# Router logits from four wide products and sixteen float32 transposes, with the expert weights spread ahead of the V projection

## The chip, the cores and the metric

The kernel runs on the 8 cores of one Trainium2 chip. The metric is the device time of the slowest core in microseconds (us), for one call. Each core has its own share of the work, and no core waits for another: core c takes batch element c // 2 and half of the heads (c % 2).

## The reference

One transformer layer on x of shape (4, 2048, 4096). An attention block and a mixture of low-rank experts read the same normalised input, and their results are multiplied:

```python
xn = _layernorm(x)
s = attention(xn)                  # 32 query heads, 16 KV heads, head size 128, causal, SCALE = 1/sqrt(32)
base = einsum('bsd,od->bso', xn, base_W)
logits = einsum('bsd,ed->bse', xn, router_W)         # 8 experts
probs = softmax(logits); top_vals, top_idx = top_k(probs, 2)
rw = top_vals / sum(top_vals)
w_dense = sum(one_hot(top_idx, 8) * rw[..., None])   # 8 weights for each token, 6 of them zero
mid = einsum('bsd,edr->bser', xn, lora_A) * w_dense[..., None]     # r = 16
ffn = base + 2 * einsum('bser,erd->bsd', mid, lora_B)
x = x + s * silu(ffn)
```

## The kernel before

Each core computes 2048 tokens (T) by 2048 output columns. The contraction runs over 4096 features in 32 chunks of 128 partitions (NCH). The kernel is written in phases, with one list of instructions for each engine (`Em.emit`). Letters name the lists: T is TensorE (PE), V is VectorE (DVE), S is ScalarE (ACT), P is GpSimd (POOL), Y is SyncE (SP). Each list is played in the order in which its instructions were emitted, with waits on semaphores; **the position of an emit between instructions of other engines means nothing, only the order within its own list does.** So an instruction at the head of a list holds back all that stands behind it on that engine.

- **Phase A** (L210 to L304). The transposed input xT is loaded in 32 chunks by POOL's queue, cast to bf16 on the way, into `xnT` (all of `arena`). ACT squares each chunk (L222) and PE sums both over the partitions with a stationary operand of one column (L229, L235). DVE and ACT make the mean and the inverse deviation of each token. Two float32 products with a single row of ones (L280, L284) spread them over the partitions, and DVE normalises `xnT` in place (L299, L302). Ahead of this SP's list holds small constants (L194) and four copies of the residual input from `xsel` to `out`, 4 MB each, from DRAM to DRAM (L199). The last DMAs of the kernel add to `out`.
- **Phase B** (L310 to L454). Q and K: 24 blocks of 128 outputs, in each four stretches of 512 tokens (`ts`), 32 matmuls each (L339). ACT evicts (L348), SP stores to DRAM. Then the **router** (L356 to L371): for each of 16 token blocks (`tc`) 32 matmuls whose stationary operand is 128 x 128 of `xnT` and whose moving operand is the 8 columns of the router's weights for that chunk; DVE copies each 128 x 8 result into `lgn` (L369). Then the **expert-weight chain** (L373 to L413): for each of 16 blocks ten small DVE operations and two ACT exponentials (L391, L394), each waiting for the one before, which leave the 8 weights of each token in `wd_sb`; semaphore `cw` counts the blocks. Then the loads of the low-rank matrices into `lA_sb` and `lB_sb` by POOL's queue (L418, L419) and the **V projection**: four blocks of 256 columns (`vog`), for each a weight load (L426, POOL) and 16 groups of 32 matmuls (L437) with one matmul for the bias (L443); ACT evicts each group from one of two PSUM banks, `pg0` and `pg1` (L448).
- **Phase C** (L456 to L549). First the **spreading of the expert weights** (L463 to L488): 16 transposes of `wd_sb` (L469), two DVE copies (L473), four matmuls that repeat each of the 8 rows 16 times (L481) and four DVE copies into `wdbig` (L485). Then the low-rank product (L497, 4 x 32 matmuls), masked with `wdbig` (L506), then the base product with weights loaded in 8 blocks (L520, L531), with the low-rank part added (L537), SiLU (L543) and a store.
- **Phase D** is the attention (L560 to L781).

Buffers share memory by hand: `rrow`, `rb_sb` and `mb_sb` of phase A and `lA_sb`, `lB_sb` of phase C lie in the same `vsb`; the two V weight buffers (`vwbuf`) cover the Q/K weight buffers.

Of the kernel before, what the change touches and what calls it, by code (L numbers as in the profile page):

```python
# [8 lines left out]
F32 = mybir.dt.float32  # L9
# [5 lines left out]
T = 2048  # L15
# [59 lines left out]
def build_program():  # L75
    nc = bass.Bass("TRN2", target_bir_lowering=False)

    xT = nc.dram_tensor("xT", [C, T], F32, kind="ExternalInput")
    xsel = nc.dram_tensor("xsel", [T, 2048], F32, kind="ExternalInput")
# [14 lines left out]
    oneri = nc.dram_tensor("oneri", [1, 128], F32, kind="ExternalInput")  # L94
    onerbi = nc.dram_tensor("onerbi", [1, 128], BF16, kind="ExternalInput")

# [11 lines left out]
    with ExitStack() as stack:  # L108
# [7 lines left out]
        rt_sb = en(nc.sbuf_tensor("rt_sb", [128, 256], BF16))  # L116
        idb = en(nc.sbuf_tensor("idb", [128, 128], BF16))
        mask_sb = en(nc.sbuf_tensor("mask_sb", [128, 128], BF16))
        repl_sb = en(nc.sbuf_tensor("repl_sb", [8, 128], BF16))
# [16 lines left out]
        xnT = arena  # L136
# [13 lines left out]

        rrow = vsb32[0:1, 0:2048]
        rb_sb = vsb[:, 4096:6144]
        mb_sb = vsb[:, 8192:10240]
# [28 lines left out]
        def acquire(name, scale=1):  # L182
            u = use.get(name, 0)
            use[name] = u + 1
            return ("f_" + name, scale * u)

        def fcnt(name):
            return ("f_" + name, em.c("f_" + name))

        em.emit("V", lambda E: nc.vector.memset(konst[:, 0:1], EXP_SHIFT), inc=("kon", 1))  # L190
        em.emit("V", lambda E: nc.vector.memset(konst[:, 1:2], EPS), inc=("kon", 1))
        for dst, src in [(bq_sb, bqT), (bk_sb, bkT), (idb, idbi), (mask_sb, maski),
                         (repl_sb, repli), (onec, oneci), (oner, oneri), (onerb, onerbi)]:
            em.emit("Y", lambda E, d=dst, sr=src: E.dma_start(d[:, :], sr[:, :]),  # L194
                    inc=("kload", 16))
        em.emit("P", lambda E: E.dma_start(bv_sb[:, :], bvr[:, :]), inc=("kloadp", 16))
        em.emit("P", lambda E: E.dma_start(rt_sb[:, :], rti[:, :]), inc=("kloadp", 16))
        for i in range(4):
            em.emit("Y", lambda E, i=i: E.dma_start(  # L199
                out[i * 512:(i + 1) * 512, :], xsel[i * 512:(i + 1) * 512, :]),  # L200
                inc=("dpre", 16))
        KL = em.c("kload")
# [106 lines left out]
        if "B" in PHASES:  # L309
            def wsrc(dram, blk, width):  # L310
                r = dram.rearrange("(c p) n -> p c n", p=128)
                return r[:, :, blk * width:(blk + 1) * width]

            ANRM = em.c("anrm")
            wld = {0: 0, 1: 0}
            for og in range(24):
# [9 lines left out]
                for ts in range(4):  # L326
# [6 lines left out]
                    for ch in range(NCH):  # L333
# [21 lines left out]
                        waits=[fcnt(pname)], inc=("f_qkst%d" % psl, 16))  # L355
            rt_base = {0: em.c("f_pav0"), 1: em.c("f_pav1")}  # L356
            for tc in range(16):
                psl = tc % 2
                pname = "pav%d" % psl
                pp = pav[psl]  # L360
                aq = acquire(pname)
                for ch in range(NCH):
                    em.emit("T", lambda E, pp=pp, ch=ch, tc=tc: nc.tensor.matmul(  # L363
                        pp[:, 0:8], xnT[:, ch * T + tc * 128: ch * T + tc * 128 + 128],
                        rt_sb[:, ch * 8:(ch + 1) * 8],
                        start=(ch == 0), stop=(ch == NCH - 1)),
                        waits=[aq] if ch == 0 else (),
                        inc=("clg", 1) if ch == NCH - 1 else None)
                em.emit("V", lambda E, pp=pp, tc=tc: nc.vector.tensor_copy(  # L369
                    lgn[:, tc * 8:(tc + 1) * 8], pp[:, 0:8]),  # L370
                    waits=[("clg", em.c("clg"))], inc=("f_" + pname, 1))  # L371

            for tc in range(16):  # L373
# [46 lines left out]
            BMM_QK = em.c("bmm")  # L420

            for vog in range(4):
# [33 lines left out]
        if "C" in PHASES:  # L456
# [5 lines left out]

            for half in range(2):  # L463
                pname = "pg%d" % half
                aq = acquire(pname)
                for i in range(8):
                    tc = half * 8 + i
                    w = [("cw", 16), aq] if i == 0 else ()
                    em.emit("T", lambda E, half=half, i=i, tc=tc: nc.tensor.transpose(  # L469
                        pgb[half][0:8, i * 128:(i + 1) * 128],  # L470
                        wd_sb[:, tc * 8:(tc + 1) * 8], idb[:, :]),
                        waits=w, inc=("ctr", 1))
                em.emit("V", lambda E, half=half: nc.vector.tensor_copy(  # L473
                    wdT_sb[:, half * 1024:(half + 1) * 1024], pgb[half][0:8, 0:1024]),
                    waits=[("ctr", em.c("ctr"))], inc=("f_" + pname, 1))
            WDT = [fcnt("pg0"), fcnt("pg1")]
            for ts in range(4):
                psl = ts % 2
                pname = "pav%d" % psl
                aq = acquire(pname)  # L480
                em.emit("T", lambda E, ts=ts, psl=psl: nc.tensor.matmul(  # L481
                    pav[psl][:, :], repl_sb[:, :], wdT_sb[:, ts * 512:(ts + 1) * 512],
                    start=True, stop=True),
                    waits=WDT + [aq] if ts == 0 else [aq], inc=("cwb", 1))
                em.emit("V", lambda E, ts=ts, psl=psl: nc.vector.tensor_copy(  # L485
                    wdbig[:, ts * 512:(ts + 1) * 512], pav[psl][:, :]),
                    waits=[("cwb", em.c("cwb"))], inc=("f_" + pname, 1))
            WDB = [fcnt("pav0"), fcnt("pav1")]  # L488

# [317 lines left out]
def _host_prep(inputs):  # L807
# [8 lines left out]

    ident = np.eye(128, dtype=ml_dtypes.bfloat16)
    masku = np.triu(np.ones((128, 128), np.float32)).astype(ml_dtypes.bfloat16)
    repl = np.zeros((8, 128), np.float32)
# [15 lines left out]
    for c in range(8):  # L835
# [15 lines left out]
            lAi=lA2, lBi=np.ascontiguousarray(lBf[:, qsel]).astype(np.float32),  # L851
            rti=rt2, idbi=ident, maski=masku, repli=repl,
            oneci=onec, oneri=oner, onerbi=onerb,
# [15 lines left out]
```

How the kernel before makes its waits and increments, by code:

```python
    def play(self, eng, E):  # L65
        for wl, fn, il in self.ops[eng]:
            for (h, v) in wl:
                E.wait_ge(h, v)
            if fn is not None:
                ins = fn(E)
                if il is not None:
                    ins.then_inc(*il)
```

## Time and profile before

| | |
|---|---|
| two runs | 2368.14 and 2370.90 us, median 2369.52 us |
| the profiled execution's own time | 2369.87 us |
| its span on the slowest core (core 0), first to last instruction | 2368.0 us |
| spans of all cores | 2351.9 to 2368.0 us |
| mean granted TensorE clock by core | 0.895 to 0.924 of full |
| busy in the span | PE 1846.6 us (78%), ACT 552.7, DVE 337.9, POOL 93.6 |
| on core 0: phase A's sums end | about 212 us |
| the last Q/K matmul, then the router | up to 996.8 us, then up to 1019.0 us |
| the V projection | 1018.8 to 1307.0 us |
| the base product | 1366.4 to about 1837 us, then attention to the end |

All times inside the span are of core 0. A granted clock of 1.0 is TensorE at 2.4 GHz and 0.5 is 1.2 GHz; a mean in between is a mix of the two. PE's weight loads (PEld) run beside its matmuls, and the end of a matmul is modelled, so the spacing of starts says more than the duration of one.

### The profile page before, as it was taken

What the parts mean: (1) busy time and instruction counts of PE and PEld (TensorE: products, weight loads), DVE (VectorE), ACT (ScalarE), POOL (GpSimd) and SP (SyncE); (2) the same over time, 40 slices, a digit from 0 to 9 for tenths busy, and PEclk for the clock granted to TensorE, in tenths of its full rate; (3) what the DMA queues carried; (4) which work ended last, traced back from release to release, by engine and by line L of the source; (5) the groups of instructions that cost most, each with busy time, mean ns of one, the idle gap of its engine ahead of it and who ended that gap; (6) DMA issues with size and microseconds to landing.
All of it is one profiled execution on the core that took longest, in us unless ns stands there. A gap on an engine that the chain in (4) does not pass through costs nothing.

```text
span 2368.0 us, 33865 instructions; the slowest of 8 cores (2351.9 to 2368.0 us)
## 1 busy us (share of the span) xinstructions
PE 1846.6 (78%) x13156; PEld 1166.1 (49%) x13156; DVE 337.9 (14%) x1058; ACT 552.7 (23%) x677; POOL 93.6 (4%) x92
## 2 busy tenths in 40 slices
PE   1054349999999999929999699999999547576773
PEld 0011014444444444527888288888888224343442
DVE  0002760000000000040000100000000445333223
ACT  0054000101010010001010011111111438587783
POOL 0011000000000000000000000000000000000000
PEclk6598569999999999959999899999999669898997
DMA  9999005455554444450330344344431464535124
GB/s 158 161 168 119 0 5 56 54 58 57 60 61 57 56 54 58 71 63 18 54 53 19 37 69 72 72 74 72 74 72 37 136 123 145 94 117 123 63 77 89
DMA packets 230861, 177.97 MB, mean 75 GB/s; under 512 B 123571, under 2 KB 218932, under 8 KB 226228
## 3 DMA queue, kind: packets, MB, share of 16 engines
q0 software_dynamic: 155408, 85.53, 31.0%
q1 hardware_dynamic: 72996, 73.51, 12.1%
q10 hardware_dynamic: 2304, 16.78, 2.0%
q8 instruction: 110, 1.80, 0.3%
q14 instruction: 43, 0.35, 0.1%
HBM read 194.20 MB, written 67.11 MB: 110 GB/s over the span
## 4 chain that ended last, share of the span: by engine, by line
PE 65%; DVE 9%; DMA 9%; ACT 8%; issue 4%; another core or an unknown queue 3%; SPq 0%; DVEq 0%; POOL 0%; ACTq 0%; POOLq 0%
PE pg L339 28%; PE pg L531 19%; PE pg L437 10%; ACT arena L729 7%; DMA arena<-xT 4%; DMA out<-arena 3%; PE pav L639 2%; DVE arena L302 2%; DVE arena L299 2%; DVE arena L770 2%; DVE arena L742 2%; PE psB L722 1%; PE pg L497 1%; DMA wstr<-bwT 1%
## 5 line engine op out<-in xcount | busy, mean ns | idle before, releaser
L339 PE MATMUL pg<-arena,wstr 128*128 128x512 bf16 x3072 | 677.1, 382 | 68.5 <-DVE arena L302 68.5
L339 PEld LDWEIGHTS pg<-arena,wstr 128*128 128x128 bf16 x3072 | 300.8, 98 | 445.9 <-issue 87.9
L531 PE MATMUL pg<-wstr,arena 128*128 128x256 bf16 x4096 | 463.2, 273 | 25.3 <-DMA wstr<-bwT 25.3
L531 PEld LDWEIGHTS pg<-wstr,arena 128*128 128x128 bf16 x4096 | 401.0, 98 | 73.9 <-issue 25.8
L437 PE MATMUL pg<-wstr,arena 128*128 128x256 bf16 x2048 | 239.0, 276 | 39.9 <-ACT vsb L448 39.9
L437 PEld LDWEIGHTS pg<-wstr,arena 128*128 128x128 bf16 x2048 | 196.8, 99 | 71.9 <-issue 40.1
L729 ACT ACTIVATE arena<-psB,konst 128x1024 bf16<-128x1024 f32 x160 | 178.1, 1113 | 113.8 <-PE psB L722 112.2
L729 ACT ACTIVATE arena<-psA,konst 128x1024 bf16<-128x1024 f32 x160 | 177.9, 1112 | 34.0 <-PE psA L722 30.3
L639 PE MATMUL pav<-vsb,arena 128*128 128x129 bf16 x960 | 83.1, 238 | 110.8 <-DVE arena L742 110.8
L348 ACT ACTIVATE vsb<-pg,bq_sb 128x512 bf16<-128x512 f32 x64 | 44.0, 687 | 504.0 <-PE pg L339 504.0
L722 PE MATMUL psA<-arena 128*128 128x512 bf16 x320 | 106.2, 416 | 57.0 <-ACT arena L729 29.7
L639 PEld LDWEIGHTS pav<-vsb,arena 128*128 128x128 bf16 x960 | 67.8, 106 | 158.2 <-issue 148.8
L543 ACT ACTIVATE vsb<-pg 128x256 f32<-128x256 f32 x128 | 49.0, 383 | 407.6 <-PE pg L537 366.7
L229 PE MATMUL psA<-arena,onec 128*1 128x512 bf16 x64 | 20.7, 407 | 145.3 <-ACT vsb L222 145.3
L722 PE MATMUL psB<-arena 128*128 128x512 bf16 x320 | 107.0, 419 | 10.1 <-ACT arena L729 8.4
L369 DVE COPY vsb<-pav 128x8 f32<-128x8 f32 x16 | 2.7, 167 | 678.7 <-PE pav L363 678.7
L639 PEld LDWEIGHTS pg<-vsb,arena 128*128 128x128 bf16 x1216 | 83.5, 102 | 29.5 <-issue 8.1
L639 PE MATMUL pg<-vsb,arena 128*128 128x129 bf16 x1216 | 93.3, 229 | 0.0
L222 ACT ACTIVATE vsb<-arena 128x2048 bf16<-128x2048 bf16 x32 | 61.1, 1909 | 137.3 <-DMA arena<-xT 110.2
L229 PEld LDWEIGHTS psA<-arena,onec 128*1 128x1 bf16 x64 | 3.8, 82 | 161.5 <-issue 161.5
L448 ACT ACTIVATE vsb<-pg 128x256 bf16<-128x256 f32 x64 | 24.4, 383 | 215.7 <-PE pg L443 204.0
L722 PEld LDWEIGHTS psA<-arena 128*128 128x128 bf16 x320 | 25.2, 103 | 98.2 <-issue 95.1
(80 smaller groups left out, 744.1 us busy)
## 6 DMA issues: line engine op xcount, KB each, us to landing
arena<-xT POOLq DMA_DIRECT2D x32, 512.0 KB, 11.9
wstr<-wqT POOLq DMA_DIRECT2D x16, 1024.0 KB, 17.5
wstr<-bwT POOLq DMA_DIRECT2D x8, 2048.0 KB, 20.3
gH<-vsb SPq DMA_DIRECT2D x128, 128.0 KB, 1.9
arena<-gH ACTq DMA_DIRECT2D x16, 1024.0 KB, 5.4
out<-arena POOLq DMA_DIRECT2D x16, 1024.0 KB, 14.7
Qs<-vsb SPq DMA_DIRECT2D x64, 128.0 KB, 2.0
wstr<-wkT POOLq DMA_DIRECT2D x8, 1024.0 KB, 14.1
```

What stands on the lines that cost most here:

```text
L222: em.emit("S", lambda E, b=b, c=c: nc.scalar.activation(sqb[b][:, :], xnT[:, c * T:(c + 1) * T], AF.Square), waits=w, inc=("asq", 1))
L299: em.emit("V", lambda E, c=c: nc.vector.tensor_mul(xnT[:, c * T:(c + 1) * T], xnT[:, c * T:(c + 1) * T], rb_sb[:, :]), waits=w, inc=("anrm ...
L302: em.emit("V", lambda E, c=c: nc.vector.tensor_add(xnT[:, c * T:(c + 1) * T], xnT[:, c * T:(c + 1) * T], mb_sb[:, :]), waits=[("anrm", em. ...
L339: em.emit("T", lambda E, pp=pp, sl=sl, ch=ch, ts=ts: nc.tensor.matmul(pp[:, :], wbuf[sl][:, ch * 128:(ch + 1) * 128], xnT[:, ch * T + ts * ...
L437: em.emit("T", lambda E, pp=pp, sl=sl, ch=ch, tc=tc: nc.tensor.matmul(pp[:, 0:256], xnT[:, ch * T + tc * 128: ch * T + tc * 128 + 128], vw ...
L531: em.emit("T", lambda E, pp=pp, sl=sl, ch=ch, tc=tc: nc.tensor.matmul(pp[:, 0:256], xnT[:, ch * T + tc * 128: ch * T + tc * 128 + 128], bw ...
L543: em.emit("S", lambda E, psl=psl, pp=pp: nc.scalar.activation(gstage[psl][:, :], pp[:, 0:256], AF.Silu), waits=[gw, aqs], inc=("f_" + pnam ...
L639: nc.tensor.matmul(pt[:, 0:129], wT[wsl][:, kc * 512 + qc * 128: kc * 512 + qc * 128 + 128], vslots[:, kc * 8 + i, :], start=(kc == 0), st ...
L722: nc.tensor.matmul(ps[:, uu * 512:(uu + 1) * 512], k_slot[ksl][:, kc * 128:(kc + 1) * 128], q_slot[qsl][:, :], start=True, stop=True),
L729: nc.scalar.activation(wT[wsl][:, kc0 * 512: kc0 * 512 + 1024], ps[:, 0:1024], AF.Exp, bias=konst[:, 0:1], scale=SCALE),
L742: em.emit("V", lambda E, wsl=wsl, off=off: nc.vector.tensor_mul(wT[wsl][:, off:off + 128], wT[wsl][:, off:off + 128], mask_sb[:, :]), wait ...
L770: em.emit("V", lambda E, qc=qc: nc.vector.tensor_mul(s_sb[:, qc * 2048:(qc + 1) * 2048], s_sb[:, qc * 2048:(qc + 1) * 2048], g_slot[qc][:, ...
```

## The change

Four edits, in the order of the code:

1. A float32 identity `idf` is loaded among the constants. The four copies from `xsel` to `out` are emitted after phase A's code instead of before it.
2. The router's product is turned round. For each of four stretches of 512 tokens, 32 matmuls have the router's 8 columns as stationary operand and 512 columns of `xnT` as moving operand; DVE copies each 8 x 512 result into `lgT_sb`, which lies in 8 partitions of `vsb` where `lA_sb` lies later. Sixteen float32 transposes bring `lgT_sb` into one PSUM bank, and one DVE copy fills `lgn`. The chain itself is as before, but waits for that copy.
3. The load of `lA_sb` waits for the transposes (`ctg` 16), since they read the memory that it fills.
4. The spreading of the expert weights stands ahead of the V projection.

```diff
@@ constants @@
-        for dst, src in [(bq_sb, bqT), (bk_sb, bkT), (idb, idbi), (mask_sb, maski),
+        for dst, src in [(bq_sb, bqT), (bk_sb, bkT), (idb, idbi), (idf, idfi),
+                         (mask_sb, maski),
                          (repl_sb, repli), (onec, oneci), (oner, oneri), (onerb, onerbi)]:
...
-        for i in range(4):
-            em.emit("Y", lambda E, i=i: E.dma_start(
-                out[i * 512:(i + 1) * 512, :], xsel[i * 512:(i + 1) * 512, :]),
-                inc=("dpre", 16))
@@ after phase A's code, at the head of phase B @@
+            for i in range(4):
+                em.emit("Y", lambda E, i=i: E.dma_start(
+                    out[i * 512:(i + 1) * 512, :], xsel[i * 512:(i + 1) * 512, :]),
+                    inc=("dpre", 16))
@@ router @@
+        lgT_sb = vsb32[0:8, 0:2048]
...
-            for tc in range(16):
-                psl = tc % 2
+            for ts in range(4):
+                psl = ts % 2
...
                 for ch in range(NCH):
-                    em.emit("T", lambda E, pp=pp, ch=ch, tc=tc: nc.tensor.matmul(
-                        pp[:, 0:8], xnT[:, ch * T + tc * 128: ch * T + tc * 128 + 128],
-                        rt_sb[:, ch * 8:(ch + 1) * 8],
+                    em.emit("T", lambda E, psl=psl, ch=ch, ts=ts: nc.tensor.matmul(
+                        pav[psl][0:8, :], rt_sb[:, ch * 8:(ch + 1) * 8],
+                        xnT[:, ch * T + ts * 512: ch * T + ts * 512 + 512],
...
-                em.emit("V", lambda E, pp=pp, tc=tc: nc.vector.tensor_copy(
-                    lgn[:, tc * 8:(tc + 1) * 8], pp[:, 0:8]),
+                em.emit("V", lambda E, psl=psl, ts=ts: nc.vector.tensor_copy(
+                    lgT_sb[:, ts * 512:(ts + 1) * 512], pav[psl][0:8, :]),
...
+            LGT = [("f_pav0", em.c("f_pav0")), ("f_pav1", em.c("f_pav1"))]
+            pname_tr = "pg0"
+            aq_tr = acquire(pname_tr)
+            for tc in range(16):
+                w = LGT + [aq_tr] if tc == 0 else ()
+                em.emit("T", lambda E, tc=tc: nc.tensor.transpose(
+                    pg[0][:, tc * 8:(tc + 1) * 8], lgT_sb[:, tc * 128:(tc + 1) * 128],
+                    idf[0:8, 0:8]),
+                    waits=w, inc=("ctg", 1))
+            em.emit("V", lambda E: nc.vector.tensor_copy(
+                lgn[:, :], pg[0][:, 0:128]),
+                waits=[("ctg", 16)], inc=("f_pg0", 1))
...
-                w = [("f_pav%d" % (tc % 2), rt_base[tc % 2] + tc // 2 + 1)]
+                w = [("f_pg0", em.c("f_pg0"))] if tc == 0 else []
@@ loads of the low-rank matrices @@
-            em.emit("P", lambda E: E.dma_start(lA_sb[:, :], lAi[:, :]), inc=("cld", 16))
+            em.emit("P", lambda E: E.dma_start(lA_sb[:, :], lAi[:, :]),
+                    waits=[("ctg", 16)], inc=("cld", 16))
```

The spreading of the expert weights (L463 to L488 of the kernel before) is the same text in its new place, just ahead of `for vog in range(4)`.

TensorE's list around the router, before; `pg` are the PSUM banks of the Q, K and V groups, `pav` those of the router:

```order
L339 MATMUL pg<-arena,wstr 128x512 x31
L363 MATMUL pav<-rt_sb,arena 128x8 [waits f_pav0]
L363 MATMUL pav<-rt_sb,arena 128x8 x31
L363 MATMUL pav<-rt_sb,arena 128x8 [waits f_pav1]
L363 MATMUL pav<-rt_sb,arena 128x8 x31
```

Such groups of 32 stand there sixteen times in all, and the first V matmul follows the last of them directly. TensorE's list around the router in the changed kernel, up to the first V groups; `idf` and `idb` are the float32 and the bf16 identity:

```order
L365 MATMUL pav<-arena,rt_sb 8x512 [waits f_pav1]
L365 MATMUL pav<-arena,rt_sb 8x512 x31
L379 MATMUL pg<-idf,vsb 128x8 [waits f_pav0,f_pav1,f_pg0]
L379 MATMUL pg<-idf,vsb 128x8 x15
L442 MATMUL pg<-idb,vsb 8x128 [waits cw,f_pg0]
L442 MATMUL pg<-idb,vsb 8x128 x7
L442 MATMUL pg<-idb,vsb 8x128 [waits cw,f_pg1]
L442 MATMUL pg<-idb,vsb 8x128 x7
L454 MATMUL pav<-vsb,repl_sb 128x512 [waits f_pg0,f_pg1,f_pav0]
L454 MATMUL pav<-vsb,repl_sb 128x512 [waits f_pav1]
L479 MATMUL pg<-wstr,arena 128x256 [waits bv0,f_pg0]
L479 MATMUL pg<-wstr,arena 128x256 x31
```

A wait for `cw`, the end of the chain, now stands on TensorE ahead of the V projection. The same engine at the end of the V projection, before:

```order
L437 MATMUL pg<-wstr,arena 128x256 x32
L443 MATMUL pg<-bv_sb,onerb 128x256
L469 MATMUL pg<-idb,vsb 8x128 x16
L481 MATMUL pav<-vsb,repl_sb 128x512 x4
L497 MATMUL pg<-arena,vsb 128x512 x128
```

And there in the changed kernel:

```order
L479 MATMUL pg<-wstr,arena 128x256 x32
L485 MATMUL pg<-bv_sb,onerb 128x256
L513 MATMUL pg<-arena,vsb 128x512 x128
```

The low-rank product now follows the last V group directly. POOL's list from the last Q/K weight load on, in the changed kernel; the rows before differ only in line numbers and in that L418 waits for nothing:

```order
L327 DMA wstr<-wkT 128x32x128 [waits bwu1]
L432 DMA vsb<-lAi 128x4096 [waits ctg]
L434 DMA vsb<-lBi 128x2048
L468 DMA wstr<-wvT 128x32x256 [waits bmm,bwu0,bwu1] x2
L468 DMA wstr<-wvT 128x32x256 [waits bvu0]
```

All loads of V weights stand behind the new wait. SP's list at its head, before and (second piece) changed:

```order
L194 DMA oner<-oneri 1x128
L194 DMA onerb<-onerbi 1x128
L199 DMA out<-xsel 64x16384 x4
L353 DMA Qs<-vsb 128x512 [waits f_pg0]
L353 DMA Qs<-vsb 128x512 [waits f_pg1]
```

```order
L198 DMA idb<-idbi 128x128
L198 DMA idf<-idfi 128x128
L198 DMA mask_sb<-maski 128x128
L198 DMA repl_sb<-repli 8x128
L198 DMA onec<-oneci 128x1
L198 DMA oner<-oneri 1x128
L198 DMA onerb<-onerbi 1x128
L315 DMA out<-xsel 64x16384 x4
L357 DMA Qs<-vsb 128x512 [waits f_pg0]
```

The four copies stand in the same place of SP's list, with one more constant ahead of them and no wait.

## Rows read from the trace of the kernel before

**Rows 1.** The page: busy time by engine; DMA's busy tenths in 40 slices of the span.

```profile
PE 1846.6 (78%) x13156; PEld 1166.1 (49%) x13156; DVE 337.9 (14%) x1058; ACT 552.7 (23%) x677; POOL 93.6 (4%) x92
...
DMA  9999005455554444450330344344431464535124
```

**Rows 2.** Chain of waits, 990 to 1080 us: start, length, what.

```profile
997.01 7.64 PE pav L363 x299
1004.65 5.08 issue
1009.72 3.52 PE pav L363 x126
1013.24 3.21 issue
```

**Rows 3.** Waits, 985 to 1100 us: total us, times, longest.

```profile
PE pg L437 <- ACT vsb L448: 39.9, 1, 39.9
```

**Rows 4.** Timeline, 985 to 1080 us: start, length, engine, line, tiles [idle before].

```profile
1019.14 0.16 DVE L376 TENSOR_REDUCE nm<-vsb 128x1 f32<-128x8 f32 x1
...
1022.23 0.15 DVE L376 TENSOR_REDUCE nm<-vsb 128x1 f32<-128x8 f32 x1
...
1024.31 3.67 PE L437 MATMUL pg<-wstr,arena 128*128 128x256 bf16 x32
...
1068.12 6.29 PE L437 MATMUL pg<-wstr,arena 128*128 128x256 bf16 x32 [39.93 <-ACT vsb L448]
...
1068.68 0.23 DVE L410 TENSOR_SCALAR vsb<-keep,inv 128x8 bf16<-128x8 f32 x1
...
1074.55 3.67 PE L437 MATMUL pg<-wstr,arena 128*128 128x256 bf16 x32
...
1078.36 1.81 PE L437 MATMUL pg<-wstr,arena 128*128 128x256 bf16 x15
```

**Rows 5.** Whole chain of waits: the Q/K product on TensorE.

```profile
337.99 659.01 PE pg L339 x3041
```

**Rows 6.** Windows: us, PE, PEld, DVE, ACT, POOL busy, PEclk, DMA share, GB/s.

```profile
0.00:190.00 190.00, 52.14 (x194) 16.07 (x195) 0.09 (x2) 49.01 (x26) 16.76 (x35) 0.72 0.99 162
189.00:212.00 23.00, 14.76 (x64) 4.91 (x64) 0.00 (x0) 13.97 (x8) 4.97 (x5) 1.00 1.06 155
340.00:997.00 657.00, 657.00 (x3044) 297.03 (x3042) 0.00 (x0) 64.58 (x94) 37.96 (x24) 1.00 0.50 57
1311.60:1315.80 4.20, 4.20 (x13) 1.54 (x13) 0.83 (x2) 0.00 (x0) 0.00 (x0) 0.61 0.02 4
```

**Rows 7.** Groups by line: busy us, mean ns of one.

```profile
L244 DVE COPY wstr<-psA 1x512 f32<-1x512 f32 x2 | 1.3, 674 | 211.2 <-PE pg L235 211.2
L653 DVE TENSOR_SCALAR arena<-pav,recip 128x128 f32<-128x128 f32 x128 | 44.9, 351 | 39.8 <-DVE recip L648 22.3 <-DMA out<-arena 17.5
L280 PEld LDWEIGHTS pg<-vsb,oner 1*128 1x128 f32 x8 | 2.0, 304 | 29.2 <-issue 29.2
```

**Rows 8.** Timeline of TensorE, 1305 to 1342 us.

```profile
1306.96 1.36 PE L469 MATMUL pg<-idb,vsb 128*8 128x128 bf16 x16
...
1311.57 29.49 PE L497 MATMUL pg<-arena,vsb 128*128 128x512 bf16 x128
```

**Rows 9.** DMA issues of the lines 418, 419 and 426: us to landing, min/median/max.

```profile
DMA to landing us min/median/max: 20.4/20.4/20.4
DMA to landing us min/median/max: 23.3/23.3/23.3
DMA to landing us min/median/max: 20.5/20.7/31.9
```

**Rows 10.** Timeline of phase A, 190 to 225 us.

```profile
192.60 0.59 PE L229 MATMUL psA<-arena,onec 128*1 128x512 bf16 x2 [0.97 <-ACT vsb L222]
...
193.03 0.59 PE L229 MATMUL psB<-arena,onec 128*1 128x512 bf16 x2
...
195.52 0.59 PE L229 MATMUL psA<-arena,onec 128*1 128x512 bf16 x2 [1.04 <-ACT vsb L222]
```

More of the change, by code:

```diff
@@ L94, in build_program @@
     oneri = nc.dram_tensor("oneri", [1, 128], F32, kind="ExternalInput")
+    idfi = nc.dram_tensor("idfi", [128, 128], F32, kind="ExternalInput")
     onerbi = nc.dram_tensor("onerbi", [1, 128], BF16, kind="ExternalInput")
@@ L117, in build_program @@
         idb = en(nc.sbuf_tensor("idb", [128, 128], BF16))
+        idf = en(nc.sbuf_tensor("idf", [128, 128], F32))
         mask_sb = en(nc.sbuf_tensor("mask_sb", [128, 128], BF16))
@@ L355, in build_program @@
                         waits=[fcnt(pname)], inc=("f_qkst%d" % psl, 16))
-            rt_base = {0: em.c("f_pav0"), 1: em.c("f_pav1")}
-            for tc in range(16):
-                psl = tc % 2
+            for ts in range(4):
+                psl = ts % 2
                 pname = "pav%d" % psl
-                pp = pav[psl]
                 aq = acquire(pname)
                 for ch in range(NCH):
-                    em.emit("T", lambda E, pp=pp, ch=ch, tc=tc: nc.tensor.matmul(
-                        pp[:, 0:8], xnT[:, ch * T + tc * 128: ch * T + tc * 128 + 128],
-                        rt_sb[:, ch * 8:(ch + 1) * 8],
+                    em.emit("T", lambda E, psl=psl, ch=ch, ts=ts: nc.tensor.matmul(
+                        pav[psl][0:8, :], rt_sb[:, ch * 8:(ch + 1) * 8],
+                        xnT[:, ch * T + ts * 512: ch * T + ts * 512 + 512],
                         start=(ch == 0), stop=(ch == NCH - 1)),
@@ L368, in build_program @@
                         inc=("clg", 1) if ch == NCH - 1 else None)
-                em.emit("V", lambda E, pp=pp, tc=tc: nc.vector.tensor_copy(
-                    lgn[:, tc * 8:(tc + 1) * 8], pp[:, 0:8]),
+                em.emit("V", lambda E, psl=psl, ts=ts: nc.vector.tensor_copy(
+                    lgT_sb[:, ts * 512:(ts + 1) * 512], pav[psl][0:8, :]),
                     waits=[("clg", em.c("clg"))], inc=("f_" + pname, 1))
+            LGT = [("f_pav0", em.c("f_pav0")), ("f_pav1", em.c("f_pav1"))]
[10 more added lines that the diff above has]
+                waits=[("ctg", 16)], inc=("f_pg0", 1))
+            rt_base = None
             for tc in range(16):
                 sl8 = lgn[:, tc * 8:(tc + 1) * 8]
-                w = [("f_pav%d" % (tc % 2), rt_base[tc % 2] + tc // 2 + 1)]
+                w = [("f_pg0", em.c("f_pg0"))] if tc == 0 else []
                 em.emit("V", lambda E, sl8=sl8, tc=tc: nc.vector.reduce_max(
@@ L416, in build_program @@
                         waits=[("cw", 16)], inc=("dbg", 16))
-            em.emit("P", lambda E: E.dma_start(lA_sb[:, :], lAi[:, :]), inc=("cld", 16))
+            em.emit("P", lambda E: E.dma_start(lA_sb[:, :], lAi[:, :]),
+                    waits=[("ctg", 16)], inc=("cld", 16))
             em.emit("P", lambda E: E.dma_start(lB_sb[:, :], lBi[:, :]), inc=("cld", 16))
             BMM_QK = em.c("bmm")
+            for half in range(2):
+                pname = "pg%d" % half
+                aq = acquire(pname)
+                for i in range(8):
+                    tc = half * 8 + i
+                    w = [("cw", 16), aq] if i == 0 else ()
+                    em.emit("T", lambda E, half=half, i=i, tc=tc: nc.tensor.transpose(
+                        pgb[half][0:8, i * 128:(i + 1) * 128],
+                        wd_sb[:, tc * 8:(tc + 1) * 8], idb[:, :]),
+                        waits=w, inc=("ctr", 1))
+                em.emit("V", lambda E, half=half: nc.vector.tensor_copy(
+                    wdT_sb[:, half * 1024:(half + 1) * 1024], pgb[half][0:8, 0:1024]),
+                    waits=[("ctr", em.c("ctr"))], inc=("f_" + pname, 1))
+            WDT = [fcnt("pg0"), fcnt("pg1")]
+            for ts in range(4):
+                psl = ts % 2
+                pname = "pav%d" % psl
+                aq = acquire(pname)
+                em.emit("T", lambda E, ts=ts, psl=psl: nc.tensor.matmul(
+                    pav[psl][:, :], repl_sb[:, :], wdT_sb[:, ts * 512:(ts + 1) * 512],
+                    start=True, stop=True),
+                    waits=WDT + [aq] if ts == 0 else [aq], inc=("cwb", 1))
+                em.emit("V", lambda E, ts=ts, psl=psl: nc.vector.tensor_copy(
+                    wdbig[:, ts * 512:(ts + 1) * 512], pav[psl][:, :]),
+                    waits=[("cwb", em.c("cwb"))], inc=("f_" + pname, 1))
+            WDB = [fcnt("pav0"), fcnt("pav1")]
             for vog in range(4):
@@ L461, in build_program @@
             CLD = em.c("cld")
[L463 to L488, printed above, removed]
             for ts in range(4):
@@ L817, in _host_prep @@
     ident = np.eye(128, dtype=ml_dtypes.bfloat16)
+    identf = np.eye(128, dtype=np.float32)
     masku = np.triu(np.ones((128, 128), np.float32)).astype(ml_dtypes.bfloat16)
@@ L851, in _host_prep @@
             lAi=lA2, lBi=np.ascontiguousarray(lBf[:, qsel]).astype(np.float32),
-            rti=rt2, idbi=ident, maski=masku, repli=repl,
+            rti=rt2, idbi=ident, idfi=identf, maski=masku, repli=repl,
             oneci=onec, oneri=oner, onerbi=onerb,
```

## The prediction

> **What bounds the kernel now.** I read the page first: TensorE is busy 78% of the span, no other engine over 23% [rows 1]. So the whole follows TensorE's list, and an edit costs or saves what it adds to or takes from that list and its waits. Then the chain of waits around the router, the waits of that stretch and the timeline, since a wait there hides what stands in parallel with it. The reader is to see three things.
>
> First, the router before takes less than its 512 matmuls suggest. Its first 299 end within 7.64 us, 26 ns for each; two stops of 5.08 and 3.21 us, in which TensorE waited for nothing that the profile shows, are the rest [rows 2]. From 997.0 us to the chain's start at 1019.1 us [rows 2, 4] it is 22.0 us and a handing-over of 0.1.
>
> Second, TensorE already stands still behind the expert-weight chain. The chain runs from 1019.14 us to 1068.91 us, 49.8 us, one block of ten DVE steps every 3.09 us (1022.23 - 1019.14) [rows 4]. Two V groups are computed beside it. Then both banks are full, and ACT's eviction stands behind the chain's exponentials in ACT's list: TensorE waits 39.9 us for that eviction [rows 3]. So the chain is on the path before as after; all that it covers now is these two groups.
>
> Third, a V group takes 3.81 us at the full clock (1074.55 to 1078.36), but the first after the standstill 6.43 us (1068.12 to 1074.55), that is 2.62 us more [rows 4].
>
> **The change part by part**, as differences on TensorE's path.
>
> *Router: +5.7 us.* 512 matmuls of 8 columns become 128 of 512 columns. The price of one is the Q/K product's: 3041 in 659.01 us are 216.7 ns each [rows 5], so 128 take 27.7 us instead of 22.0. A matmul costs by its moving columns, and 128 x 512 are sixteen times 512 x 8. The clock stays up, since it is 1.00 through the Q/K product, and also where phase A has stationary operands of one column only and short pauses [rows 6]; there the spacing is 0.43 us for two, 215 ns each [rows 10]. The two stops I take as gone: 256 instructions in 27.7 us instead of 1024 in 14.
>
> The Trainium skill ("TensorE: Matmul & The Clock Gate", Back-to-back issue gap) gives about 131 ns for each 512-column matmul in a real stream. By that the router would take an estimated 16.8 us and the sum would be 10.9 us less. The trace disagrees with 216.7 ns [rows 5], and I go by the trace; it is a rival below.
>
> *From the last router matmul to the start of the chain: +6.2 us.* Before, the chain starts 0.1 us behind it. Now come the last DVE copy of 8 x 512, 0.67 us by the copy of 1 x 512 [rows 7], then the sixteen float32 transposes, one DVE copy of 128 x 128 float32, 0.35 us [rows 7], and three handings-over between engines at some 0.1 to 0.25 us, say 0.4 us. The trace has no float32 transpose. From below: a weight load and an 8-column matmul in bf16 take 26 ns in the old router [rows 2], so 0.4 us for sixteen. From above: a float32 weight load of 128 columns takes 304 ns at the lower clock, and the trace shows two records for each float32 product (8 for four) [rows 7]; were each transpose two such loads with nothing overlapped, sixteen would take 9.7 us. I take one load each, 16 x 0.304 = 4.9 us, the row that is nearest by shape. Sum 0.67 + 4.9 + 0.35 + 0.4 less 0.1 = 6.2 us.
>
> On this the skill has two rules that pull apart. "FP8 and Floating Point Precision", TensorE Precision Notes, has true float32 at four passes; "TensorE: Matmul & The Clock Gate", Terms, says that transpose mode is four times faster for float32. The first would put the transposes near my upper end, the second near the lower. No run here shows which.
>
> *Chain: as long as before, 49.8 us.* It starts 11.9 us later, at 1031.0 us, and ends at 1080.8 us.
>
> *Spreading of the expert weights, now between chain and V: 6.8 us.* Before it stood between V and the low-rank product and took 4.6 us, from 1306.96 to 1311.57 us [rows 8]. Now TensorE comes out of a pause of some 50 us, and after one of 39.9 us it was at the lower clock [rows 4]. At worst the transposes' 1.36 us double and the products' four 0.2 us more each: +2.2 us. I take that; the lower end is 4.6.
>
> *V projection.* Before: two groups beside the chain, then from 1068.12 us 62 groups, 2.62 + 62 x 3.81 = 238.8 us, to 1306.96. Now 64 groups, and all of them behind the chain: 2.6 + 243.8 = 246.4 us. I keep the whole slow first group: the few matmuls of the spreading don't hold the clock, as the low-rank product shows, which begins right behind them at 0.61 [rows 6]. Start 1080.8 + 0.1 + 6.8 = 1087.7 us, end 1334.1 us.
>
> *Low-rank product: -1.8 us.* It follows the V groups without a pause, at the full clock: 128 x 216.7 = 27.7 us instead of 29.5 [rows 8]. End 1334.1 + 27.7 = 1361.8 us against 1341.1 us. **From there on all is as before, 20.7 us later.**
>
> *Loads behind the new wait: nothing, with 11 us of cover.* The low-rank matrices were loaded during the Q/K product; now their load waits for the transposes, and with it, in the same list, the first two V weight loads, which used to run under the router. Issued at 1030.6 us, the low-rank pair lands after 23.3 us and a V load after 20.7 more, had they to run one after the other [rows 9]: 1075 us plus some 2 us to issue, against 1087.7 us when the first V matmul wants them. Were the V load at its slowest (31.9 us, two together), it would land about at that time, a microsecond late at worst. The chain is this cover; with a chain 15 us shorter the loads would be next.
>
> *Copies to `out` and the identity: nothing.* SP's list has the copies in the same place, without a wait; they are issued one small DMA later, some 0.4 us. The DMA engines are at 0.99 or above through that stage [rows 6], so order changes nothing in what must pass before the last chunk.
>
> Sum: the profiled execution's 2369.87 us plus 20.7 are 2390.6; the median of the runs is 0.35 us lower. **Forecast: 2390 us, 0.9% slower.**
>
> **The rivals.**
>
> *The copies really leave phase A (faster).* Phase A waits for the input, with the DMA engines full for the first four slices [rows 1], and the four copies take their part. Late in it chunks pass every 2.92 us (192.60 to 195.52) [rows 10]; 32 at that pace are 93 us, and with the first load the stage would end some 105 us before its 212 us. The time would be 2390 - 105 = 2285 us. It holds only if something stands between the constants and the copies in SP's list, or the DMA queues serve the inputs first and the copies after them. Nothing stands there, and the copies' 0.4 us is little against a stage of 200 us: against it. 3 in 100.
>
> *The router overlaps better (less slow).* Eight stationary columns load faster than 128, and consecutive matmuls might run closer. At the old router's length the time would be 2390 - 5.7 = 2384 us. Phase A with one column shows 215 ns all the same [rows 10]. 4 in 100. The skill's 131 ns would be this case.
>
> *The clock falls in the router.* With 8 of 128 columns in use, at the pace of half the clock (433 ns) 128 matmuls take 55.4 us, 27.7 us more: 2418 us. The 1.00 of phase A with one column speaks against it [rows 6], its 0.72 while waiting for data [rows 6] a little for it. 4 in 100.
>
> *The V weights come late.* If the low-rank pair and two V loads, all eight cores at once, take 55 us and more instead of the 44 of my sum, V starts up to 10 us later: 2400 us. For it: those landings were never seen four deep. 6 in 100.
>
> **How the numbers follow.** The forecast has 83 in 100. Its own bounds: transposes 4.5 us less or 4.8 more, spreading 2.2 less, first group 2.6 less, loads 1 more: 2381 to 2396. With the pacing of other stages, a few microseconds, and the late loads, I give 2377 to 2402. What can be told from no change is about 2%, or 47 us: below 2322 or above 2417. Only the first rival lies below, 3 in 100; the clock rival lies on the upper bound, half of its 4 and a little for two cases together make 3; within 2% are 94.
>
> **What would show it.** In the profile after: 128 router matmuls spaced 216 ns, about 28 us, clock near 1.00; the copy into `lgn` at about 1031 us; the wait of TensorE for the chain now at the transposes of `wd_sb`, about 50 us long, and none for ACT's eviction; 64 V groups from about 1087 us; the low-rank product in 27.7 us; `out<-xsel` still issued in the first 10 us. The prediction is wrong if the sixteen transposes take over 10 us, if the V projection waits for its weights, or if phase A's sums end elsewhere than at 212 us.

## The result, and the profile after

The changed kernel takes 2387.88 us in the median of 11 runs, against 2371.24 us for the kernel before (10 runs). The ratio is 1.0075 (95% interval 1.0064 to 1.0086), 17.8 us slower by that ratio. The forecast was 2390 us (2377 to 2402), 20.7 us slower. Ratios leave out runs in which a whole die was slowed by a lower clock, so they are not quite those of the medians.

The page of the changed kernel, on its slowest core:

```profile
span 2386.1 us, 33085 instructions; the slowest of 8 cores (2367.6 to 2386.1 us)
...
PE 1850.9 (78%) x12788; PEld 1161.0 (49%) x12788; DVE 340.0 (14%) x1047; ACT 552.7 (23%) x677; POOL 93.8 (4%) x92
```

There are 368 fewer matmuls on TensorE, and no less busy time [rows 1]; the two pages are of different cores, 6 and 0. What moved is to be read from the stage. All times below are of core 0 unless said otherwise, as in the rows of before. This is the timeline from the router to the first V groups (start, length, engine, line, tiles, idle before it):

```profile
997.12 27.79 PE L365 MATMUL pav<-arena,rt_sb 128*8 128x512 bf16 x128
...
1025.01 0.68 DVE L371 COPY vsb<-pav 8x512 f32<-8x512 f32 x1 [6.23 <-PE pav L365]
...
1025.94 1.12 PE L379 MATMUL pg<-idf,vsb 8*128 8x8 f32 x16 [1.04 <-DVE vsb L371]
1027.17 0.29 DVE L383 COPY vsb<-pg 128x128 f32<-128x128 f32 x1 [1.48 <-PE pg L379]
1027.64 0.55 POOL L432 DMA_DIRECT2D vsb<-lAi  x1 [83.33 <-PE pg L379]
1027.66 0.16 DVE L390 TENSOR_REDUCE nm<-vsb 128x1 f32<-128x8 f32 x1 [0.20 <-DVE vsb L383]
...
1028.71 3.39 POOL L468 DMA_DIRECT2D wstr<-wvT  x2
...
1078.57 0.23 DVE L424 TENSOR_SCALAR vsb<-keep,inv 128x8 bf16<-128x8 f32 x1
...
1079.05 1.86 PE L442 MATMUL pg<-idb,vsb 128*8 128x128 bf16 x16 [51.99 <-DVE vsb L424]
...
1084.59 6.41 PE L479 MATMUL pg<-wstr,arena 128*128 128x256 bf16 x32
...
1091.14 3.67 PE L479 MATMUL pg<-wstr,arena 128*128 128x256 bf16 x32
```

The reader is to see one column of work where there were two [rows 4]: router, copy, transposes, copy, chain, spreading, V, each behind the last. TensorE now stands still for 52.0 us for DVE's last result, where it stood still for 39.9 us for an eviction on ACT [rows 3]. The V groups next to the chain are gone. The waits of the same stretch (us in total, times, longest) say it in two lines:

```profile
POOL vsb L432 <- PE pg L379: 83.3, 1, 83.3
...
PE pg L442 <- DVE vsb L424: 52.0, 1, 52.0
```

POOL's 83.3 us are the new wait at the head of the weight loads (before, POOL waited 52.3 us for the end of the Q/K product there). It held nothing up: no V matmul waits for `wstr`. And the end of the V projection:

```profile
1327.36 3.67 PE L479 MATMUL pg<-wstr,arena 128*128 128x256 bf16 x32
1330.95 0.28 PE L485 MATMUL pg<-bv_sb,onerb 1*128 1x256 bf16 x1
1331.17 27.80 PE L513 MATMUL pg<-arena,vsb 128*128 128x512 bf16 x128
```

The low-rank product ends at 1358.97 us against 1341.06 [rows 8], 17.9 us later on core 0. That is the size of the measured loss. In the means of the eight cores the low-rank product ends 18.8 us later, the base product starts 18.8 us later (1382.3 against 1363.5 us) and the span is 19.4 us longer, all within the ratio's interval (15 to 20 us), so nothing after this stage is seen to take part. (A single core misleads here: on core 0 alone the base product starts 14.5 us later, since the wait for its first weights differs by some 5 us between cores.)

The copies are where they were, issued at 5.11 us instead of 4.36:

```profile
5.11 2.65 SPq L315 DMA_DIRECT2D out<-xsel  x4
```

### The profile page after: what moved, and what is told of

Read it like the earlier page. It is cut to its first block, busy times and chain, and to the rows that moved or that the text cites. A ratio compares the mean times of both kernels' runs of the same rounds, so it can differ in the third digit from the quotient of the medians.

```text
span 2386.1 us, 33085 instructions; the slowest of 8 cores (2367.6 to 2386.1 us)
## 1 busy us (share of the span) xinstructions
PE 1850.9 (78%) x12788; PEld 1161.0 (49%) x12788; DVE 340.0 (14%) x1047; ACT 552.7 (23%) x677; POOL 93.8 (4%) x92
## 4 chain that ended last, share of the span: by engine, by line
PE 65%; DVE 9%; DMA 9%; ACT 7%; another core or an unknown queue 4%; issue 4%; DVEq 0%; SPq 0%; POOL 0%; ACTq 0%; POOLq 0%
PE pg L343 28%; PE pg L547 19%; PE pg L479 10%; ACT arena L745 7%; DMA arena<-xT 4%; DMA out<-arena 3%; PE pav L655 2%; DVE arena L302 2%; DVE arena L299 2%; DVE arena L786 2%; DVE arena L758 1%; PE psB L738 1%; PE pg L513 1%; PE pav L365 1%
```

## The experiments

Ratios are to the kernel before, run in the same job. To compare traces of different jobs, I also take **the stage**: from the start of the last Q/K matmul to the start of the last low-rank matmul. Before it is 344.0, 344.2 and 343.5 us on cores 0, 4 and 7 (996.63 to 1340.67 on core 0). In the changed kernel it is 361.8, 361.7 and 361.9: 17.9 us more on average. The mean of all eight cores is 343.3 before (341.6 to 344.2) and 361.7 after (361.6 to 361.9), 18.4 us more. The comparisons below go by these means.

### The spreading moved alone

```diff
 (the kernel before; L463 to L488 moved, router unchanged)
             BMM_QK = em.c("bmm")
+            for half in range(2):
...
+            WDB = [fcnt("pav0"), fcnt("pav1")]
             for vog in range(4):
```

> Edit 4 alone: the kernel before, with the spreading of the expert weights moved ahead of the V projection; the router stays as it was. Theory (what covered the chain is lost): the chain still ends at 1068.9 us, the spreading takes 5.6 us there at the lower clock, then 64 V groups instead of 62 stand behind the chain, and the low-rank product runs in 27.8 instead of 29.5 us: its end moves by 7.9 us, ratio to before 1.0033. Rival A (all of the loss is the turned router, the move only shifts work): ratio 1.000. Rival B (all of the loss is the wait for the chain at the head of TensorE's list): 18 us, ratio 1.0075.

Measured: 2379.78 us, ratio 1.0038 (1.0023 to 1.0054). The stage is 353.1, 351.7 and 351.8 us on the three cores and 351.4 in the mean of eight, 8.1 us more than before. TensorE's timeline on core 4:

```profile
1068.67 1.86 PE L427 MATMUL pg<-idb,vsb 128*8 128x128 bf16 x16 [50.26 <-DVE vsb L410]
...
1074.20 6.30 PE L463 MATMUL pg<-wstr,arena 128*128 128x256 bf16 x32
```

The wait for the chain is 50.26 us instead of 39.9 [rows 3], since two groups no longer stand beside it, and 5.5 us of spreading come on top before V starts. The interval holds the expected 1.0033 and excludes both rivals.

### The router turned alone

```diff
 (the changed kernel)
-            (the spreading, L434 to L461, ahead of for vog)
+            (the same text behind the V projection, as in the kernel before)
```

> The changed kernel with the spreading back behind the V projection: turned router, float32 transposes, waiting load. Theory: the chain starts at 1027.7 us and ends at 1078.8 us, and the third V group waits for ACT until about 1078 us as it did until 1068.1: 9.8 us more, ratio to before 1.0042; with the edit of the other run it adds up to the 17.9 us of both. Rival (late weights): the first V weights, issued behind the transposes, land so late that the first two groups end after the chain; then V's third group starts later than 1080 us and the ratio is over 1.005.

Measured: 2381.28 us, ratio 1.0053 (1.0027 to 1.0079). The stage is 352.3 us on each of the three cores and 353.1 in the mean of eight (352.3 to 354.0), 9.7 us more than before. Its timeline of TensorE on core 0:

```profile
1057.08 6.00 PE L453 MATMUL pg<-wstr,arena 128*128 128x256 bf16 x32 [28.31 <-DMA wstr<-wvT]
...
1063.22 3.67 PE L453 MATMUL pg<-wstr,arena 128*128 128x256 bf16 x32
...
1079.71 4.95 PE L453 MATMUL pg<-wstr,arena 128*128 128x256 bf16 x32 [12.61 <-ACT vsb L464]
```

Here the late weights can be seen: with V's first group free to start, it waits 28.3 us for them. They come at 1057 us, the two groups end by 1067 us, and TensorE still waits 12.6 us for ACT's eviction behind the chain; on the other cores it is 12.3 to 16.3 us. So the late load costs nothing, as the theory said, and this trace gives the cover by measurement: 12 to 16 us with two V groups beside the chain. The ratio itself, 1.0053 with a wide interval, doesn't tell the two theories apart; the start of the third group does (1079.71, with a Q/K product that ended 1.9 us later than before: 9.7 us more on core 0, 10.0 in the mean of eight, against the expected 9.8).

The two parts are 8.1 and 9.7 us of stage, 17.8 together, against 18.4 for both. By ratio it is 0.0038 + 0.0053 against 0.0075. They add up within what the runs vary.

### The logits in other memory, the load without its wait

```diff
-        lgT_sb = vsb32[0:8, 0:2048]
+        lgT_sb = vsb32[0:8, 3072:5120]
...
             em.emit("P", lambda E: E.dma_start(lA_sb[:, :], lAi[:, :]),
-                    waits=[("ctg", 16)], inc=("cld", 16))
+                    inc=("cld", 16))
```

> The changed kernel with the transposed logits in memory that nothing loads into, so the load of the low-rank matrices waits for nothing and POOL issues it during the Q/K product, and the V loads at the router's start. Theory: the changed kernel's chain takes 51.1 us instead of 49.8 because three DVE operations are stretched to up to 1.3 us while POOL issues its loads at 1028 to 1032 us; here they are not, the chain takes 49.8 us and the whole 1.3 us less than the changed kernel, ratio to before 1.0070. Rival (the stretches are chance, or come from the transfers and not from issuing): long DVE operations of over 1 us are in the chain again and it takes 51 us. For both: no 10 us are gained by the earlier loads, since the chain covers them.

Measured: 2387.22 us, ratio 1.0072 (1.0053 to 1.0090). First DVE in the changed kernel, while POOL issues at 1028 to 1032 us:

```profile
1030.00 0.41 DVE L417 TENSOR_SCALAR keep<-vsb,trow 128x8 f32<-128x8 f32 x1
1030.52 0.17 DVE L421 TENSOR_TENSOR keep<-keep,vsb 128x8 f32<-128x8 f32 x1
1030.79 1.31 DVE L424 TENSOR_SCALAR vsb<-keep,inv 128x8 bf16<-128x8 f32 x1
1030.93 1.17 DVE L390 TENSOR_REDUCE nm<-vsb 128x1 f32<-128x8 f32 x1
```

Then the same operations of the first block here:

```profile
1030.64 0.23 DVE L417 TENSOR_SCALAR keep<-vsb,trow 128x8 f32<-128x8 f32 x1
1030.98 0.17 DVE L421 TENSOR_TENSOR keep<-keep,vsb 128x8 f32<-128x8 f32 x1
1031.26 0.23 DVE L424 TENSOR_SCALAR vsb<-keep,inv 128x8 bf16<-128x8 f32 x1
1031.39 0.15 DVE L390 TENSOR_REDUCE nm<-vsb 128x1 f32<-128x8 f32 x1
```

The stretched operations are gone, and from the first block to the last the chain takes 46.8 us (1028.3 to 1075.1) instead of 48.0 (1027.7 to 1075.6); before, it was 46.6. This is no chance of one look. The same three operations are long on all eight cores of the changed kernel and on all eight of the kernel with the router turned alone, which issues the same loads there, and in none of the other traces. They also end when POOL's issues end: the first at 1030.41 us and the other two at 1032.10, where POOL's two issues of V weights end at 1030.42 and 1032.10.

The transfers themselves are not the cause. In the changed kernel they go on at a DMA share of 1.00 to 1.24 (the last but one column) long after POOL is done, and there no operation of the chain is stretched:

```profile
1030.00:1032.00 2.00, 0.00 (x0) 0.00 (x0) 1.78 (x4) 0.00 (x0) 2.00 (x2) 0.50 1.03 201
1032.00:1036.00 4.00, 0.00 (x0) 0.00 (x0) 2.32 (x15) 0.30 (x2) 0.10 (x1) 0.50 1.00 196
1036.00:1050.00 14.00, 0.00 (x0) 0.00 (x0) 7.64 (x45) 1.51 (x10) 0.00 (x0) 0.50 1.24 153
```

The stage is 359.4 us in the mean of eight cores, 2.3 less than in the changed kernel: 1.2 us are the chain, and the rest is in the first V group, which takes 5.10 us here (from 1084.05) instead of 6.41, as the clock comes back earlier in it. Why it does so isn't shown. The ratios can't tell 2.3 us (1.0072 against 1.0075). Nothing near 10 us is gained by the earlier loads, which is the other half of the cover's proof.

### The first edit alone

```diff
-        (bq_sb, bqT), (bk_sb, bkT), (idb, idbi), (mask_sb, maski), ...
+        (bq_sb, bqT), (bk_sb, bkT), (idb, idbi), (idf, idfi), (mask_sb, maski), ...
...
 (the four copies emitted behind phase A's code)
```

> Edit 1 alone: the float32 identity among the constants, and the four copies written behind phase A's code. Theory: SP's list is the same but for one small DMA, ratio 1.000 within 0.001, the copies issued by 8 us and the sums of phase A done at about 212 us. Rival (the copies now leave phase A): about 105 us faster, ratio 0.956.

Measured: 2372.66 us, ratio 1.0013 (0.9995 to 1.0032). The copies are issued at 5.19 us:

```profile
5.19 2.62 SPq L313 DMA_DIRECT2D out<-xsel  x4
```

The rival is out by far. Whether the small constant costs a microsecond in phase A (by core its sums end from 0.2 us earlier to 1.5 us later than before) stays below the resolution.

### The copies with a real wait

```diff
-        for i in range(4):
-            em.emit("Y", lambda E, i=i: E.dma_start(
-                out[i * 512:(i + 1) * 512, :], xsel[i * 512:(i + 1) * 512, :]),
-                inc=("dpre", 16))
...
             AST = em.c("astat")
+            for i in range(4):
+                em.emit("Y", lambda E, i=i: E.dma_start(
+                    out[i * 512:(i + 1) * 512, :], xsel[i * 512:(i + 1) * 512, :]),
+                    waits=[("astat", AST)] if i == 0 else (), inc=("dpre", 16))
```

> The kernel before, but the first of the four copies from xsel to out waits until the sums of phase A are done (all 256 matmuls of the statistics). Theory (phase A is bound by the DMA engines, and the copies take their part): one chunk of the input every 2.92 us, the sums done at about 105 us instead of 212 us, the copies run beside the normalisation, in which the DMA engines were idle; the whole 105 us faster, ratio 0.956. Rival A (the inputs alone fill the stage, or all cores share a limit that the copies don't touch): under 20 us gained. Rival B (the copies now collide with the first Q/K weights and stores): the sums end early, but at least half of it is given back in the Q/K product.

Measured: 2266.81 us, ratio 0.9583 (0.9550 to 0.9615). The end of the sums in its timeline:

```profile
109.63 0.59 PE L231 MATMUL pg<-vsb,onec 128*1 128x512 bf16 x2
110.32 3.06 SPq L237 DMA_DIRECT2D out<-xsel  x2
```

And two of its windows (columns as in rows 6):

```profile
0.00:110.00 110.00, 62.46 (x256) 20.29 (x256) 0.09 (x2) 62.21 (x33) 21.79 (x40) 1.00 1.01 158
110.00:210.00 100.00, 16.16 (x21) 5.13 (x20) 73.92 (x66) 3.91 (x2) 0.00 (x0) 0.53 1.01 165
```

The sums end at 110 us instead of 212, the copies fill the next 100 us, in which DVE normalises, and the last Q/K matmul starts at 894.9 us instead of 996.6. By the ratio the end is 99 us earlier (91 to 107), so most of it reaches the end, and nothing is seen to be given back. Phase A also runs at a clock of 1.00 instead of 0.72 [rows 6]: the pauses for data are shorter, with TensorE busy for 57% of the stretch (62.46 of 110 us) instead of 27% (52.14 of 190). This is what the rival of the prediction would have been worth, 99 us by the ratio against the 105 it was priced at; edit 1 didn't do it because it moved text, not a place in SP's list.

### The chain between the V groups

```diff
-            for tc in range(16):
+            def chain(tc):
                 sl8 = lgn[:, tc * 8:(tc + 1) * 8]
...
                 for tc in range(16):
+                    if vog == 0:
+                        chain(tc)
                     gi = vog * 16 + tc
```

> The kernel before, with block tc of the chain emitted just ahead of V group tc of the first 256 columns, so that ACT's list has two exponentials, an eviction, two exponentials and so on; nothing else is changed. Theory (TensorE's 39.9 us wait is ACT's order, not the chain's result, which V doesn't need): the wait goes, and the slow first group behind it: 40 + 2.6 us, less what a group waits now and then for an eviction behind an exponential; ratio 0.982. Rival (the chain then runs at half its pace, and V groups wait for it at each eviction): TensorE waits some 1 us in each of 16 groups, ratio 0.989.

Measured: 2336.08 us, ratio 0.9863 (0.9828 to 0.9898). TensorE's timeline behind the router:

```profile
1019.96 5.34 PE L439 MATMUL pg<-wstr,arena 128*128 128x256 bf16 x32
...
1025.44 3.67 PE L439 MATMUL pg<-wstr,arena 128*128 128x256 bf16 x32
...
1029.25 3.67 PE L439 MATMUL pg<-wstr,arena 128*128 128x256 bf16 x32
```

And of the waits, 985 to 1100 us:

```profile
DVE inv L397 <- ACT trow L394: 18.9, 16, 1.6
```

The groups follow each other every 3.81 us with the chain beside them, and TensorE has no wait for an eviction. DVE waits longer for the exponentials, 18.9 us in 16 pieces where it was 8.0, and the chain takes 60.7 us instead of 49.8; both cost nothing, since V no longer waits for them. V ends 42.5 us earlier on core 0 as counted from the last Q/K matmul (267.4 instead of 309.9 us), 41.0 in the mean of eight, as expected. So the standstill of the kernel before was one of order in ACT's list and not one of data. The ratio was less sure than the trace, so the same kernel was measured again.

> The interleaved kernel once more, in more rounds: its first ratio was 0.9863 (0.9828 to 0.9898), while its trace has the V projection ending 41 us earlier. Theory: the gain passes whole to the end, ratio 0.983. Rival (the later stages give some of it back): 0.985 or more, with the interval above 0.984.

Measured: 2326.47 us, ratio 0.9796 (0.9774 to 0.9817). The rival of 0.985 or more is out, but the expected 0.983 lies just above the interval too, and the two intervals of the same kernel don't overlap. Their traces agree better: V ends 266 to 270 us after the last Q/K matmul in both (means 268.2 and 267.2), and the stage is 40.2 and 41.6 us shorter than before. I take 0.98 to 0.986 as what it is worth, about 32 to 49 us around the 41 of the traces. That an interval from one job need not hold in another is to be kept in mind for all ratios here. Why these two differ stays open: the wait for the base product's first weights is 19 us in the second and 26 in the first on core 0, but in the mean of eight cores that is 22.7 against 24.0, far less than the 16 us between the ratios.

### Both together

The edits of the two sections before this one, in one kernel.

> Both edits of the two runs ahead of this one together. Theory: they lie in different stages and add: about 147 us faster, ratio 0.938. Rival (one eats into the other): over 0.945.

Measured: 2230.43 us, ratio 0.9406 (0.9356 to 0.9457), 141 us faster. This is the best version of the study, better than both kernels. By ratio it lies between the expected 0.938 and the 0.945 that the parts of its own job multiply to (0.9583 x 0.9863). The interval holds both, so a small loss between the two edits isn't excluded.

### The turned router where nothing is uncovered

```diff
 (the router turned alone, logits in other memory, load without its wait)
-            for tc in range(16):
+            def chain(tc):
...
+                    if vog == 0:
+                        chain(tc)
```

> Turned router and float32 transposes, low-rank load without a wait (the logits lie elsewhere), the spreading behind V, and the chain interleaved with the V groups, so that no standstill hides or uncovers anything. It shows what turning the router costs on TensorE alone. Theory: 27.7 instead of 22.0 us for the product, about 2.3 us from its end to the end of the transposes, less up to 1.6 us since the first V group starts at the full clock: the V projection starts 8 us later than in the interleaved kernel with the old router and ends 6 to 8 us later, ratio to before 1.0027 to 1.0033 above that kernel's. Rival (the turned router's cost was only what it uncovered behind the chain): V ends where it does there, the ratios agree within 0.001.

Measured: 2337.33 us, ratio 0.9846 (0.9829 to 0.9864), against 0.9796 (0.9774 to 0.9817) for the old router in the same job: 0.005 more, with intervals that don't overlap. The first V group on core 0 and, second piece, on core 1:

```profile
1027.68 3.65 PE L454 MATMUL pg<-wstr,arena 128*128 128x256 bf16 x32 [0.54 <-DVE vsb L383]
```

```profile
1027.73 5.32 PE L454 MATMUL pg<-wstr,arena 128*128 128x256 bf16 x32 [0.54 <-DVE vsb L383]
```

From the last Q/K matmul to the last V matmul it is 274.2, 275.9 and 274.2 us on cores 0, 4 and 7, against 265.8, 267.6 and 267.6 there: 7.8 us more (7.9 in the mean of eight), as expected (6 to 8). So the turned router costs TensorE some 8 us by itself: 5.7 for the product and 2.5 for the copy and the transposes behind it. On four of the eight cores (0, 2, 3 and 7) the first group runs at the full clock, 3.65 us; on the others the clock falls to 0.50 for a stretch of it, and it is as slow as behind the old router (5.0 to 6.4 us from its start to the next). The old router, in contrast, loses the full clock in every trace that has it. Two windows of the kernel before (columns as in rows 6, the clock is the last but two):

```profile
997.00:1000.00 3.00, 3.00 (x127) 3.00 (x123) 0.50 (x3) 0.69 (x1) 2.43 (x2) 1.00 0.16 49
1008.00:1018.00 10.00, 5.07 (x184) 4.99 (x185) 0.83 (x5) 0.00 (x0) 0.00 (x0) 0.50 1.32 155
```

## Why the prediction was right

The sign, the size and the path were right: 20.7 us forecast, 17.8 by ratio, and the stage in the order in which it was worked out. Term by term:

- *Router, +5.7.* 27.79 us for 128 matmuls, where the 512 took 22.09 (996.84 to 1018.93); they follow each other every 216 ns at a clock of 1.00, and the two stops are gone. The rivals of a fallen clock and of a closer overlap are both out: the Trainium skill's 131 ns for a 512-column matmul ("TensorE: Matmul & The Clock Gate", Back-to-back issue gap) isn't met here either. The windows of the router and of the spreading:

```profile
995.00:1026.00 31.00, 29.96 (x140) 11.91 (x138) 2.71 (x4) 0.69 (x1) 0.00 (x0) 1.00 0.02 5
...
1080.00:1085.00 5.00, 3.43 (x16) 1.32 (x14) 3.48 (x6) 0.00 (x0) 0.00 (x0) 0.50 0.00 0
```

- *To the chain's start, +6.2: this was the term that was mis-sized.* It took 2.75 us from the last matmul's end (1024.91) to 1027.66. The step that failed is the pick of one float32 weight load of 304 ns for each transpose: sixteen take 1.12 us, not 4.9. There are sixteen records and not thirty-two, their loads take 133 to 138 ns, and they follow each other every 0.06 us. The row that I took as nearest was of a plain float32 product at the lower clock, 304 ns, a little over twice as long as a load here; and the loads overlap, which gives the other half of the difference. Of the Trainium skill's two rules the one on transpose mode being faster for float32 ("TensorE: Matmul & The Clock Gate", Terms) agrees; four passes ("FP8 and Floating Point Precision", TensorE Precision Notes) isn't seen on transposes. So 3.6 us too much.
- *Chain, 49.8.* 51.1 us (1027.66 to 1078.80), 1.3 more, of which 1.2 go when no DVE operation is stretched beside POOL's issuing. I had put nothing there, though I had moved those very DMAs beside the chain.
- *Spreading, 6.8.* 5.5 us from 1079.05 to 1084.59, at a clock of 0.50; I took the worst of my bounds. 1.3 too much.
- *V projection, 246.4.* 246.6 us, with its slow first group. *Low-rank product, 27.7.* 27.8 us.
- *Loads, nothing.* They cost nothing, but the cover of 11 us was mis-sized too. The first V weights land 23.5 us after POOL starts to issue them at 1028.71, at 1052.2 us instead of 1075, and on the slowest core at 1057.2: the cover is 28 to 32 us. The two loads of the low-rank matrices landed after 8.0 and 10.4 us, where I had taken 23.3 from a stretch in which Q/K weights were loaded beside them. The view of the two V loads:

```profile
DMA to landing us min/median/max: 23.5/29.7/35.9
```

- *Copies, nothing.* Right, and shown from both sides.

The misses are -3.6, +1.3 and -1.3 us, with some 0.7 us of small ones upward: -2.9 us, which takes 20.7 to the measured 17.8. That the chain's +1.3 and the spreading's -1.3 cancel is luck: the one was put at nothing, the other taken at the worst of its bounds.

## What to carry to other kernels

When an engine stands still behind a chain, look at what else it does in that time before anything is put between them. Work that is moved from beside the standstill to behind it is paid in full, as the two V groups were here. And a list held up by order alone (ACT's evictions behind exponentials here) is cured by alternating the two kinds of work. In a kernel with one list for each engine, moving the text of an instruction changes nothing unless something of the same engine or a wait now stands ahead of it.

A matmul with few stationary columns isn't cheaper for them: turning a product with 8 moving columns into one with 512 cut the count to a quarter and cost 5.7 us.

## What the runs showed of the hardware

- Small DVE operations of 0.15 to 0.23 us took up to 1.31 us while POOL issued two large casting loads beside them, on all 16 cores of the two traces with such issues beside the chain, and their usual time where the same transfers were under way but not being issued.
- Sixteen float32 transposes of 8 x 128 took 1.12 us, the load of 128 float32 columns 133 to 138 ns at the full clock. A plain float32 product loads the same number in 304 ns at the lower clock and shows two records each [rows 7]. The transposes start 0.06 us apart, so their loads overlap.
- A router of 512 small matmuls stood still two or three times, for 6.4 to 10.2 us in all, on all 56 cores of the seven traces that have it: its matmuls took from 19.9 to 23.5 us, first start to last. The one of 128 wide ones never did. The profile's page calls these stops "issue" and names no cause, but the traces also hold the transfers that load instructions. In each of the 116 stops one such transfer of 16384 bytes lands, and TensorE goes on 1.1 to 1.6 us behind its end (in the kernel before on core 0 they end at 1008.37 and 1015.17 us, and TensorE goes on at 1009.72 and 1016.45). So the stops are waits for instructions, which the wide router, with a quarter of the instructions in more time, doesn't meet. No run changed the loading itself.
- In the old router the clock fell from 1.00 to 0.50 after 3.8 to 5.5 us of moving operands of 8 columns, on 53 of the 56 cores before the first stop, and was still 0.50 when the router ended. The small matmuls hardly felt it (in the kernel before on core 0 they start 25.1 ns apart ahead of the fall and 26.7 behind it), but V's first group did: 5.1 to 6.5 us to the start of the next instead of 3.81, on the cores of the kernel before.
- The clock stayed at 1.00 with 8 of 128 stationary columns in use and 512 moving ones for 28 us, on all eight cores, and was at 0.50 when TensorE came back from the pause of 52 us.
